# Six regroupings in a kernel of a time-warped alignment and a split-precision expert layer

### What does this kernel compute?

```python
def _dtw_cost(D):                     # D = pairwise distances of two sequences
    row0 = jnp.cumsum(D[0])
    ...
            r = d_ij + jnp.minimum(jnp.minimum(up, left), diag)
    ...
# _backtrack: walk back from the last corner, always to the cheapest of diagonal, up, left
contrib = small[i_idx] * valid[:, None].astype(small.dtype)
expanded = jnp.zeros((T_large, d), dtype=small.dtype).at[j_idx].add(contrib)
...
# expert layer: probs = softmax(h @ router_w.T); k = argmax(actor(h)) + 1
scores = jnp.where(rank < sampled_k[..., None], probs, 0.0)
for e in range(8):
    g = jnp.einsum('bsh,ih->bsi', hidden_states, gate_w[e])
    u = jnp.einsum('bsh,ih->bsi', hidden_states, up_w[e])
    y = jnp.einsum('bsi,hi->bsh', jax.nn.silu(g) * u, down_w[e])
    out = out + scores[..., e:e + 1] * y
...
x = x + jnp.tanh(g_xattn[0]) * _L0_xattn_ref(ctx_1024, _layernorm(x, axis=-1))
x = x + jnp.tanh(g_ffn[0]) * _L0_ffn_ref(_layernorm(x, axis=-1), ...)
```

### What was edited?

The distances are stored with 128 rows in one transfer (four stores, before eight), and x is handed over with its rows in another order, which a constant matrix turns back where x is added to the sum. The parts of the squared distances are spread over two banks each, two batches at a time, and the square roots are made in two pieces. The warming matmuls ahead of the path are dealt out behind the links, and their numbers are changed at three other places. The head weights are split into high and low parts, so that the head matmuls read `xT_hi` and `xT_lo`, and the copy of the whole `xT` is gone. The choice matmuls are made in two groups at tile 4 (before in one at tile 3). In the mixed tiles the up bank is released after the first product. The transposes of the last but one unit come behind the last down matmuls. The declarations of tiles, semaphores and constants are left out here: `V_CHOICES` is 4, `V_SCORES` 8 (before 7), `HALF_PAIRS` 2, and `HEAD_BANKS` is [6, 7] (before [6, 5]).

```diff
@@ -388,20 +391,21 @@
 
             return act_lo_ready, v + 1
 
-        def dist_store(m, direction):
-
-            first = m * PAIR_TOKENS % P
-            dst = bass.AP(dist_dram.tensor, m * D_PAIR + direction * BATCH * D_PROBLEM, [[D_TOKEN, PAIR_TOKENS], [D_PROBLEM, BATCH], [1, D_LINE]])
-            return dst, DT[first:first + PAIR_TOKENS, m * PAIR_TOKENS // P * DIRS + direction]
-
-        def part_pairs(part):
-
-            return range(part // DIRS * PAIRS // HALVES, (part // DIRS + 1) * PAIRS // HALVES)
+        def dist_store(part):
+
+            h, direction = part // DIRS, part % DIRS
+            dst = bass.AP(dist_dram.tensor, h * D_HALF + direction * BATCH * D_PROBLEM, [[D_TOKEN, P], [D_PROBLEM, BATCH], [1, D_LINE]])
+            return dst, DT[:, part]
 
         def pair_load(m):
 
-            src = bass.AP(dist_dram.tensor, m * D_PAIR + LAG, [[D_PROBLEM // 2, P // APART], [D_TOKEN, LANE_COLS], [1, P + LAG]])
+            first = m // HALF_PAIRS * D_HALF + m % HALF_PAIRS * LANE_COLS * D_TOKEN + LAG
+            src = bass.AP(dist_dram.tensor, first, [[D_PROBLEM // 2, P // APART], [D_TOKEN, LANE_COLS], [1, P + LAG]])
             return Dk[m:P:APART, 1:LANE_COLS + 1, 2 * LAG * m:2 * LAG * m + P + LAG], src
+
+        def dots_at(part, b):
+
+            return bank[(2 + 2 * part + b // 2) % 8][:, b % 2 * P:(b % 2 + 1) * P]
 
         def group_len(group):
 
@@ -474,12 +478,11 @@
 
             sp.wait_ge(ring_clear, 5)
             for part in range(HALVES * DIRS - 1):
-                sp.wait_ge(dist_ready, part + 1)
-                for m in part_pairs(part):
-                    sp.dma_start(*dist_store(m, part % DIRS)).then_inc(dist_stored[m], 16)
+                sp.wait_ge(dist_ready, 2 * (part + 1))
+                sp.dma_start(*dist_store(part)).then_inc(dist_stored[part // DIRS], 16)
             sp.wait_ge(cleared, 2)
             for m in range(PAIRS):
-                sp.wait_ge(dist_stored[m], 16 * DIRS)
+                sp.wait_ge(dist_stored[m // HALF_PAIRS], 16 * DIRS)
                 sp.dma_start(*pair_load(m)).then_inc(pair_in[m], 16)
             sp.dma_start(xnT[meeting, 0, 0:2 * ROWS], const_meet).then_inc(table_in, 16)
             for m in range(PAIRS):
@@ -622,17 +625,17 @@
                     .then_inc(turned_ready, 1)
 
             plain_copy(0)
+            turned_copy(1)
             turned_copy(0)
             plain_copy(1)
-            turned_copy(1)
             for part in range(HALVES * DIRS):
-                sc.wait_ge(sqdist_ready, BATCH * (part + 1))
-                own = DT[:, part, :, LAG:LAG + P]
-                nc.scalar.activation(own, own, ACT.Sqrt).then_inc(dist_ready, 1)
+                for side in range(2):
+                    sc.wait_ge(sqdist_ready, BATCH * part + 2 * (side + 1))
+                    own = DT[:, part, 2 * side:2 * side + 2, LAG:LAG + P]
+                    nc.scalar.activation(own, own, ACT.Sqrt).then_inc(dist_ready, 1)
             last = HALVES * DIRS - 1
-            sc.wait_ge(dist_ready, last + 1)
-            for m in part_pairs(last):
-                sc.dma_start(*dist_store(m, last % DIRS)).then_inc(dist_stored[m], 16)
+            sc.wait_ge(dist_ready, 2 * (last + 1))
+            sc.dma_start(*dist_store(last)).then_inc(dist_stored[last // DIRS], 16)
 
             def sign_group(group):
                 n, t = group_len(group), STARTS[group]
@@ -713,6 +716,10 @@
 
             by_token(upsum, 1, LABEL, up_label_ready)
             by_token(turned, 0, 1.0, turned_in)
+            sc.wait_ge(router_in, 48)
+            nc.scalar.activation(w_head_hi[:], w_head[:], ACT.Copy).then_inc(head_hi_ready, 1)
+            sc.wait_ge(head_low_psum, 1)
+            nc.scalar.activation(w_head_lo[:], bank[6][:, 0:HEADS], ACT.Copy).then_inc(head_lo_ready, 1)
             for i in range(SWEEP_LOWS + GAP_LOWS + BLOCK - 1, len(PIECES)):
                 move_low(i)
 
@@ -725,14 +732,9 @@
                 sc.wait_ge(xT_psum, h + 1)
                 nc.scalar.activation(xT_hi[:, h * 512:(h + 1) * 512], bank[6 + h][:], ACT.Copy).then_inc(xT_hi_ready, 1)
 
-            def whole_tokens(h):
-                sc.wait_ge(xT_lo_ready, h + 1)
-                nc.scalar.activation(xT[:, h * 512:(h + 1) * 512], bank[6 + h][:], ACT.Copy).then_inc(xT_ready, 1)
-
             roots(0)
             high_tokens(0)
             roots(1)
-            whole_tokens(0)
             nc.scalar.activation(table_junk[:], ones[:, 0:1], ACT.Silu).then_inc(act_step, 1)
 
             def silu_tile(v):
@@ -767,7 +769,6 @@
                     high_part(v - 1)
                 if v == 1:
                     high_part(1)
-                    whole_tokens(1)
                 if v == 2:
                     sc.wait_ge(actor_ones, 1)
                     for h in range(HALVES):
@@ -775,7 +776,7 @@
                         sc.wait_ge(logits_kept, h + 1)
                         nc.scalar.activation(actor[0:ACTOR, h * 512:(h + 1) * 512], bank[HEAD_BANKS[h]][0:ACTOR, :], ACT.Gelu_apprx_tanh,
                                              bias=ba1[:, 0:1]).then_inc(actor_ready, 1)
-                if v == 4:
+                if v == V_CHOICES + 1:
                     sc.wait_ge(shifted_ready, 1)
                     nc.scalar.activation(prob[:], shifted[:], ACT.Exp).then_inc(exp_ready, 1)
...
@@ -846,15 +847,17 @@
 
             dve.wait_ge(bb_ready, HALVES)
             for part in range(HALVES * DIRS):
-                h, direction = part // DIRS, part % DIRS
                 if part == 1:
                     dve.wait_ge(bb_psum, 1)
-                dve.wait_ge(dot_psum, BATCH * (part + 1))
+                    nc.vector.tensor_copy(length2[:], bank[6][:, 0:HALVES * BATCH]).then_inc(bb_kept, 1)
+                    dve.wait_ge(bb_kept, 1)
+                lengths2 = length2 if part % DIRS else bb
                 for b in range(BATCH):
-                    n = h * BATCH + b
-                    length2 = bank[6][:, n:n + 1] if direction else bb[:, n:n + 1]
-                    nc.vector.tensor_scalar(DT[:, part, b, LAG:LAG + P], bank[2 + part][:, b * P:(b + 1) * P],
-                                            length2, 0.0, ALU.add, ALU.max).then_inc(sqdist_ready, 1)
+                    if b % 2 == 0:
+                        dve.wait_ge(dot_psum, BATCH * part + b + 2)
+                    n = part // DIRS * BATCH + b
+                    nc.vector.tensor_scalar(DT[:, part, b, LAG:LAG + P], dots_at(part, b), lengths2[:, n:n + 1], 0.0, ALU.add, ALU.max)\
+                        .then_inc(sqdist_ready, 1)
 
             dve.wait_ge(ring_clear, 3)
@@ -1063,7 +1066,8 @@
                     dve.wait_ge(*low_made(v - 2))
                 product = nc.vector.tensor_tensor(out=act[:, v % 2, :], in0=silu[:, v % 2, :], in1=bank[2 + v % 2][:], op=ALU.mult)
                 if tile_of(v)[1] == MIX:
-                    link(product)
+                    product.then_inc(up_read, 1)
+                    dve.wait_ge(up_read, MIX_TILES.index(v) + 1)
                     m = tile_of(v)[2]
                     dve.wait_ge(mix_score_in[m], 16 * len(mix_pieces(m)) * (v // V_HALF + 1))
                     product = nc.vector.tensor_tensor(out=act[:, v % 2, :], in0=act[:, v % 2, :],
@@ -1129,13 +1133,13 @@
                 if v == 1:
                     low_part(1)
                     keep_logits(1)
-                if v == 3:
+                if v == V_CHOICES:
                     largest()
                     counts_first()
-                if v == 4:
+                if v == V_CHOICES + 1:
                     ranks()
                     counts_last()
-                if v == 5:
+                if v == V_CHOICES + 2:
                     scores()
                 for u in range(UNITS - 1):
                     if v == v_scale(u) and u not in SCALE_FIRST:
@@ -1162,41 +1166,54 @@
             warm_up(11)
             pe.wait_ge(cleared, 1)
 
-            def context_lengths(part):
+            def context_lengths(part, side):
                 direction = part % DIRS
                 pe.wait_ge(ctxsq_ready, direction + 1)
-                mm(bank[2 + part][:], ones[:], ctxsq[:, direction * 512:(direction + 1) * 512], start=True, stop=False)
+                mm(bank[(2 + 2 * part + side) % 8][:, 0:2 * P], ones[:],
+                   ctxsq[:, (direction * 2 + side) * 2 * P:(direction * 2 + side + 1) * 2 * P], start=True, stop=False)
 
             def turn_rows(h):
                 for n in range(h * BATCH, (h + 1) * BATCH):
                     pe.wait_ge(xn_ready, n + 1)
                     nc.tensor.transpose(bank[n // BATCH][:, n % BATCH * P:(n % BATCH + 1) * P], xn[:, n, :], ident).then_inc(xnT_psum, 1)
 
-            def dots(part):
+            def dots(part, batches=range(BATCH)):
                 h, direction = part // DIRS, part % DIRS
-                pe.wait_ge(turned_ready if direction else xnT_ready, h + 1)
-                for b in range(BATCH):
```

(129 more changed lines are left out.)

1 line of the change is left out of this document (removed).

### What did one profiled run look like?

One profiled execution on the slowest core, in us unless ns is written; L12 is line 12 of the kernel. 1 busy time (PEld: TensorE's weight loads), 2 busy tenths in 40 slices (PEclk: granted clock), 3 DMA queues, 4 the chain that ended last, 5 costly groups with the idle time before them and its releaser, 6 DMA issues.

```text
span 238.1 us, 3340 instructions
## 1 busy us (share of the span) xinstructions
PE 197.4 (83%) x867; PEld 137.6 (58%) x867; DVE 196.9 (83%) x875; ACT 125.1 (53%) x217; POOL 35.6 (15%) x28
## 2 busy tenths in 40 slices
PE   7950663966587889975989999999998999999994
PEld 2640442644363658531355658776785688878873
DVE  5763998999999996988597887978699997999982
ACT  3540055378847553899100696865344555555650
POOL 8000000000000000007600100014442220222420
PEclk9995599799999999998699997999999999999999
DMA  6059699212111212000000000042476121311201
GB/s 236 1 112 205 178 438 347 66 41 66 41 59 38 65 36 76 9 3 1 0 0 0 0 0 3 1 123 63 142 207 182 39 93 67 113 44 44 79 12 44
DMA packets 14164, 19.49 MB, mean 82 GB/s; under 512 B 1786, under 2 KB 9530, under 8 KB 13890
## 3 DMA queue, kind: packets, MB, share of 16 engines
q1 hardware_dynamic: 13154, 18.35, 25.0%
q10 hardware_dynamic: 992, 0.93, 1.2%
HBM read 15.38 MB, written 3.87 MB: 81 GB/s over the span
## 4 chain that ended last, share of the span: by engine, by line
PE 42%; DVE 39%; ACT 8%; issue 5%; DMA 3%; POOLq 1%; SPq 1%; DVEq 0%; ACTq 0%
DVE ring L884 11%; PE bank L1306 9%; PE bank L1307 8%; PE bank L1308 8%; DVE mring L879 8%; DVE mring L877 7%; PE bank L1158 3%; DVE act L1064 3%; DVE act_lo L1078 2%; PE bank L1289 2%; DMA Dk<-dist_dram 2%; DVE junk L929 2%; ACT act_hi L748 2%; PE bank L1290 2%; PE bank L1168 2%
## 5 line engine op out<-in xcount | busy, mean ns | idle before, releaser
L1211 PE MATMUL bank<-ring,c 128*128 128x256 f32 (+2 forms) x80 | 25.4, 401 | 24.2 <-DVE ring L884 24.2
L742 ACT ACTIVATE silu<-bank 128x512 f32<-128x512 f32 x42 | 25.1, 599 | 32.2 <-PE bank L1308 32.1
L1064 DVE TENSOR_TENSOR act<-silu,bank 128x512 f32<-128x512 f32 x42 | 28.7, 685 | 10.3 <-ACT silu L742 8.1
L884 DVE TENSOR_TENSOR_SCAN ring<-mring,Dk 128x33 f32<-128x33 f32 x142 | 32.2, 227 | 5.1 <-DMA Dk<-dist_dram 5.0
L641 ACT ACTIVATE K<-bank,c 128x256 f16<-128x256 f32 (+2 forms) x40 | 17.6, 509 | 35.7 <-PE bank L1212 35.7
L1306 PE MATMUL bank<-xT_hi,gu_hi 128*128 128x512 f32 x82 | 34.3, 418 | 1.0 <-DVE act L1069 0.8
L1078 DVE TENSOR_TENSOR act_lo<-act,act_hi 128x512 fp32r<-128x512 f32 x42 | 33.1, 790 | 0.4 <-DVE act L1064 0.2
L1211 PEld LDWEIGHTS bank<-ring,c 128*128 128x128 f32 x80 | 13.9, 197 | 33.5 <-DVE ring L884 32.3
L1307 PE MATMUL bank<-xT_lo,gu_hi 128*128 128x512 f32 x82 | 32.9, 401 | 0.0
L1308 PE MATMUL bank<-xT_hi,gu_lo 128*128 128x512 f32 x82 | 32.7, 398 | 0.0
L877 DVE TENSOR_TENSOR mring<-ring 128x32 f32<-128x32 f32 x142 | 27.4, 193 | 5.9
(11 more groups left out here) (189 smaller groups left out, 348.7 us busy)
## 6 DMA issues: line engine op xcount, KB each, us to landing
score_wide<-score_dram SPq DMA_DIRECT2D x16, 256.0 KB, 3.3
gu_w<-w_gu SPq DMA_DIRECT2D x1, 2688.0 KB, 10.1
sign_dram<-K SPq DMA_DIRECT2D x16, 128.0 KB, 1.7
dn_w<-w_down SPq DMA_DIRECT2D x1, 1344.0 KB, 13.6
score_mix<-score_dram SPq DMA_DIRECT2D x8, 160.0 KB, 3.4
Dk<-dist_dram SPq DMA_DIRECT2D x4, 260.0 KB, 4.3
masks<-sign_dram SPq DMA_DIRECT2D x15, 64.0 KB
dist_dram<-DT SPq DMA_DIRECT2D x6, 132.0 KB, 2.9
```

The costliest lines, as they stand in the source:

```text
L742: nc.scalar.activation(silu[:, v % 2, :], bank[v % 2][:], ACT.Silu).then_inc(silu_ready, 1)
L884: nc.vector.tensor_tensor_scan(out=ring[:, u, :], data0=mring[:, u, :], data1=Dk[:, :, t], initial=FAR, op0=ALU.min, op1=ALU.add)\
L1064: product = nc.vector.tensor_tensor(out=act[:, v % 2, :], in0=silu[:, v % 2, :], in1=bank[2 + v % 2][:], op=ALU.mult)
L1211: mm(dst, orderly, left, start=True, stop=False)
```

### How long did it take before?

| | us |
| --- | --- |
| median of 3 launches (lowest, highest) | 240.94 (239.99, 241.19) |
| the profiled execution, its span | 240.08, 238.1 |
| PE, VectorE, ScalarE, GpSimd busy | 197.4, 196.9, 125.1, 35.6 |
| distances until the first scan of the sweep | 0 to 21.62 |
| sweep, sign planes, labels | 21.62 to 106.8 |
| links over the blocks, until the first path row's first instruction | 106.8 to 118.13 |
| path, sum, normalisation, until the first gate matmul | 118.13 to 133.0 |
| experts until the last result | 133.0 to 235.9 |
| mean granted clock of TensorE, 106.8 to 117.4 | 0.69 of full speed |

### What was expected?

The prediction took no single engine as the bound, but a chain of stages cut at its joints. Six terms summed to 6.1 us; less 0.5 for VectorE, it expected 235.3 us, range 232.6 to 238.0.

### What happened to the run time?

The kernel needs nearly the same time, 0.41% less.

The kernel after took 238.31 us (median of 20 launches, 237.97 to 239.25); the kernel before, launched beside it, 239.35 us (20 launches, 238.19 to 241.19). The ratio is 0.9959, with a 95% interval of 0.9942 to 0.9976: 1.0 us faster, where 5.6 were forecast. The 235.3 us forecast were counted from 240.94 us, the median of the first three launches of the kernel before; from 239.35 us the same gain gives 233.8, so the gain was missed by 4.6 us, though the time was missed by 3.0. The profiled execution of after took 238.33 us, at its median; that of before took 240.08 us, 0.7 above its own, so the profiles' difference is larger than that of the medians.

The account below looks back on a forecast made before the run.

Parts of the forecast that it names:

- Front: Before the sweep: the second part's store leaves over a microsecond earlier, so the first distance load comes sooner; 1.3 us.
- Links: End of the fifteen links: warming by link removes the twelve warming matmuls ahead of the entry matmul; 1.2 us at most.
- Start of the experts: First gate matmul: fewer warming matmuls ahead, and ScalarE's 0.58 us copy of whole tokens gone before its table load; 0.9 us.
- Choices: Choice matmuls among the experts: splitting the sixteen thin matmuls between dense ones should keep the clock up; 1.7 us if so.
- Mixed tiles: Expert tiles where PE idles 0.83 us once for the second product and less at five others; 0.6 us gained.
- Tail: End of the kernel: 1.06 us of transposes move behind the last down matmuls, whose operand wait leaves 0.4 us.
- The rival, less warming and a falling clock: Path or first experts: less warming lets the clock fall, giving back 8 us and more, 243 us; chance of slower 0.03.
- The subtraction of 0.5 us for VectorE: Among the experts: VectorE, nearly full beside PE, takes back some of the summed gain; 0.5 us subtracted.

### Why was the prediction wrong?

It forecast 235.3 us, range 232.6 to 238.0, by six terms whose sum was 6.1 us, less 0.5 us for what would be taken back. The kernel gained 1.0 us (238.31 against 239.35, ratio 0.9959), a time just outside the range. In the two profiles the six places gained 1.55 us together, 4.55 less than the sum. The step that failed is common to the larger terms: an instruction that starts earlier in the middle of a stage was booked as time gained at the end, and the wait behind it was left out.

The main cause, as far as runs show it: three waits stand behind the gains, for the load that needs the last distance store, for six new warming matmuls ahead of the first map, and for the scores' way through DRAM. With the three taken out together (the last store sent early with another part's values, the six matmuls left out, the first score rows read from a constant table) the three stages were 1.97 us shorter and the kernel took 236.40 us, 1.9 less. That is under half of what was missing. The other 2.6 us are terms that were too large: 0.6 us each at the start of the experts, the choices and the mixed tiles, where the traces show VectorE's own work on the path, 0.7 at the front, whose cause stays open, and 0.1 elsewhere. No run takes these out; they are read from the two traces.

- **Front, 1.3 us: right until the first scan, wrong after it.** The load goes out 1.43 us earlier (15.90 against 17.33) and the first scan of the sweep starts 1.36 us earlier. The sum took this for the sweep's gain. But the loads of the later lanes need the fourth part's store, which left only 0.33 us earlier (16.63 against 16.96); the ninth scan waits 1.23 us for the third load, and 0.19 us are left at the end of the sweep, less than the scatter of this stage (87.70 to 88.15 us in four profiles with this front, 88.08 and 88.25 in two with the old one). With the last store sent early the wait was gone and the stage took 87.25 and 87.46 us in two profiles.
- **Links, 1.2 us: right about the end, blind to the beginning.** The sum priced the twelve warming matmuls in front of the entry matmul. From the last link to the path it is now 1.63 us less. The diff also puts six warming matmuls in front of the first map, which the prediction did not price: the first map came 0.89 us later after the labels. One more link waited for its map, and the links took 0.37 us longer; that the warming by link does this is read from the order of the rows, no run took it out. So 0.37 remain. With the six left out the stage was 0.82 us shorter and the granted clock stayed at 1.00, so they bought nothing there.
- **Start of the experts, 0.9 us: mis-sized, measured 0.30.** The first gate matmul did start 1.31 us earlier (131.69 against 133.00), 0.52 of it from the links. But the first product (VectorE's silu of gate times up) starts 0.90 us after the first silu, where it was 0.61: VectorE, still copying the sum to `x1` (0.69 us from 134.88), is now what the product waits for. The term was read from TensorE and ScalarE, and the stage ends on VectorE.
- **Choices, 1.7 us if the clock is kept: the clock was kept, the gain was not.** The granted clock was 1.00 from 141.7 to 150 us instead of 0.79. From tile 3 to tile 7, where VectorE does its arithmetic on the choices without a pause and TensorE waits for it, only 0.31 us were gained; at tile 10 it was 1.12 since tile 0. (The lead of 3.36 us at tile 5 was work of VectorE that the kernel before had done by then, and the other had not.) Then the scores' way through DRAM, which now starts behind later choices, set tile 11 and took 0.75 back, so the term measured 0.37. With the first score rows in place ahead of time this stage was 0.73 us shorter. The reason given for the clock, that the thin matmuls are split by dense ones, is not enough: with the choices put back at tile 3, still in two groups with three dense matmuls between them but 1.87 us of idle time ahead, the clock fell to 0.79 again and the kernel took 240.36 us beside 240.12 of before. In that run tile 10 came 0.68 us later after tile 0 than in the kernel before, so that the choices there cost 0.7 of the 1.1 us that its other stages gained; the idle time and the down product between the groups are the likely reasons, and neither was tried alone.
- **Mixed tiles (five in each half, not six), 0.6 us: wrong.** Releasing the up bank moved TensorE's idle time, 0.83 us ahead of the next up matmul, to 0.88 us ahead of the down matmul. The step that failed is that an idle time of TensorE was taken for time of the path, when VectorE's chain of products sets the pace: tiles 11 to 41 took 67.86 us, before 67.85.
- **Tail, 0.4 us: right,** measured 0.33.
- **The rival, less warming and a falling clock, did not come:** the clock was at 1.00 in every window from 94 us to the end, and higher than before at the links (1.00 against 0.72 from 106 to 117 us).

The subtraction of 0.5 us for VectorE named the right engine and was far too small. In four of the ten mixed tiles VectorE's second product takes 1.39 us instead of 0.69 while GpSimd adds two tiles, in the kernel before as in the one after; in one of them it starts at 180.06, GpSimd's 1.30 us end at 180.89 and the product's at 181.45. The Trainium skill, "SBUF — State Buffer", section "SBUF: two separate sides", has it that VectorE and GpSimd share a port pair which one of them holds for a whole instruction; these rows agree with that, and no run here takes the GpSimd instruction away.

What stays open: how much of the 1.0 us the choices at tile 4 would bring alone in the kernel before. With that part alone it took 239.41 us beside 240.25 (ratio 0.9977, interval 0.9947 to 1.0007), and its profile shows 0.04 us at tile 11.

### What carries over to other kernels?

When a wait is shortened, look for the next instruction that waits for something of the same kind, here the load two further on, and price it before the gain is booked; a gain in the middle of a chain is capped by the nearest fixed round trip behind it. A busy or idle TensorE says little where VectorE's intervals from tile to tile do not change: follow one instruction per tile through both traces and read where the lead grows and where it goes. A lead that one engine shows in the middle may be work put off, and counts only where both kernels have done the same. Warming work has to be read as work in front of whatever follows it in the same queue.

### What did the runs show of the hardware?

- Sixteen thin matmuls at tile 3 were followed by some 3 us at the lower clock level (0.63 us for a matmul that takes 0.40, mean granted clock 0.79 from 141.7 to 150 us): in the kernel before, in one group with 0.39 us of idle time ahead, and with the choices put back, in two groups of eight with three dense matmuls between them and 1.87 us of idle time ahead. The same two groups at tile 4, with dense matmuls right ahead of them, were not (1.00), in two kernels. Grouping and idle time were not varied one without the other.
- The launches spread less where the clock was held behind the choices: 1.3 us over 20 launches (237.97 to 239.25), against 3.0 for the kernel before in as many and 3.2 in 10 with the choices put back; the kernel before with the choices alone at tile 4 lay between, 1.8 in 10.
- The first 256 KB of x were there for VectorE at 3.92 to 4.11 us in five profiles and at 4.54 to 4.57 us in three, with the loads issued at the same 0.74 us. The three late ones have each one of the three edits, and the run with all three is among the early ones; so these 0.6 us are not an edit's, and they hide one of the same size in a single profile.
- A switch of ScalarE's table cost 1.28 us and no more: the load at 141.52 began as the activation before it ended (141.50), and the next one started at 142.81. The Trainium skill, "ScalarE: Activation LUTs", section "What ACT_TABLE_LOAD costs", gives 1283 ns for the load, as here, and a drain of about 1380 ns on top, which this trace does not show.
